# Two unread bf16 matmuls at the head of each attention step of TensorE

**Profile.** How to read it: one execution, slowest core, us unless ns; L and a number is a source line. 1 busy time by engine, 2 the same in 40 slices (tenths; PEclk the granted TensorE clock), 3 DMA queues, 4 the chain that set the end, 5 groups by cost and what they waited for, 6 DMA issues and landing times.

```text
span 627.4 us, 7512 instructions
## 1 busy us (share of the span) xinstructions
PE 431.4 (69%) x2157; PEld 271.2 (43%) x2157; DVE 427.7 (68%) x1050; ACT 264.9 (42%) x536; POOL 321.3 (51%) x313
## 2 busy tenths in 40 slices
PE   1999999904877877879787877789988885030000
PEld 1556657702424434434343433568777764030000
DVE  8999993184745656655589894477778788960294
ACT  0977771014356676765836355423212110020122
POOL 2677777478777777720000000007777777837312
PEclk9999996555557889786957666555555555555555
DMA  7200000000000000010000000020011111131002
GB/s 250 60 1 1 0 0 3 13 1 1 1 2 2 2 3 2 1 33 0 1 1 1 2 0 1 1 17 8 8 8 8 9 8 9 6 115 36 7 0 49
DMA packets 20528, 10.53 MB, mean 17 GB/s; under 512 B 15875, under 2 KB 19295, under 8 KB 20241
## 3 DMA queue, kind: packets, MB, share of 16 engines
q1 hardware_dynamic: 10449, 8.11, 4.5%
q0 software_dynamic: 9712, 1.91, 3.7%
q10 hardware_dynamic: 336, 0.18, 0.1%
HBM read 6.15 MB, written 3.93 MB: 16 GB/s over the span
## 4 chain that ended last, share of the span: by engine, by line
PE 36%; DVE 24%; POOL 15%; issue 13%; ACT 7%; DMA 2%; POOLq 1%; ACTq 0%; DVEq 0%
POOL last_edges L566 11%; PE ps L760 7%; PE ps L870 5%; PE ps L875 4%; PE ps L815 4%; POOL ends L624 3%; PE ps L740 3%; PE ps L864 3%; DVE negmax L1421 3%; PE ps L821 2%; DVE hot_lo L1518 2%; DVE adst_e L1509 2%; DVE big L1507 2%; PE ps L731 2%; PE ps L728 1%
## 5 line engine op out<-in xcount | busy, mean ns | idle before, releaser
L617 POOL DMA_INDIRECT state<-node_rows,src_idx x96 | 98.1, 1022 | 178.7 <-DMA node_rows<-tab 149.7
L606 POOL DMA_INDIRECT exchange<-lane_list,slot_i x104 | 105.0, 1010 | 32.2 <-issue 31.3
L1421 DVE TENSOR_REDUCE negmax<-ps 125x1 f32<-125x375 f32 x192 | 92.9, 540 | 36.9 <-PE ps L821 29.6
L566 POOL DMA_INDIRECT last_edges<-member x72 | 75.7, 1051 | 37.5 <-issue 21.6
L815 PE MATMUL ps<-big 64*125 64x375 bf16 x192 | 59.1, 408 | 10.5 <-ACT big L1019 8.4
L875 PEld LDWEIGHTS ps<-w2s,tok_x 128*125 128x125 f32 x192 | 47.4, 332 | 39.5 <-ACT tok_x L1051 22.3
L925 ACT ACTIVATE state<-ps 64x375 f32<-64x375 f32 x112 | 53.6, 478 | 15.8 <-PE ps L682 14.2
L875 PE MATMUL ps<-w2s,tok_x 128*125 128x64 f32 x192 | 43.7, 401 | 22.8 <-ACT tok_x L1051 22.1
L821 PE MATMUL ps<-big 64*125 64x375 bf16 x168 | 52.6, 416 | 8.6 <-DVE negmax L1421 8.2
L1019 ACT ACTIVATE big<-ps 125x1125 f32<-125x1125 f32 x40 | 44.5, 1111 | 23.7 <-PE ps L815 23.2
L870 PE MATMUL ps<-add_in,w1s 65*128 (+1 forms) x64 | 49.2, 882 | 0.0
(11 more groups left out here) (299 smaller groups left out, 878.1 us busy)
## 6 DMA issues: line engine op xcount, KB each, us to landing
exchange<-lane_list,slot_i POOLq DMA_INDIRECT x104
state<-node_rows,src_idx POOLq DMA_INDIRECT x96, 2.4
last_edges<-member POOLq DMA_INDIRECT x72, 2.1
big<-in_gat_dst SPq DMA_DIRECT2D x1, 1024.0 KB, 7.1
big<-in_gat_src SPq DMA_DIRECT2D x1, 1024.0 KB, 9.7
big<-maxT SPq DMA_DIRECT2D x64, 1.5 KB
upper_rows<-big SPq DMA_DIRECT2D x1, 843.8 KB
edge_rows<-big SPq DMA_DIRECT2D x1, 843.8 KB
```

Of the source, the lines that this page charges most:

```text
L566: pool.indirect_dma_start(out=last_edges, out_offset=bass.IndirectOffsetOnAxis(ap=tgt_slot_i[:, c:c + 1], axis=0), in_=tgt_val[:, c:c + 1] ...
L606: pool.indirect_dma_start(out=exchange, out_offset=bass.IndirectOffsetOnAxis(ap=slot_i[:, c:c + 1], axis=0), in_=lane_list[:, c:c + 1], in ...
L617: pool.indirect_dma_start(out=got[:, c, :], out_offset=None, in_=node_rows, in_offset=bass.IndirectOffsetOnAxis(ap=src_idx[:, c:c + 1], ax ...
L1421: v.tensor_reduce(negmax[0:P, t:t + 1, head], ps[0:P, bank + t, 0:L], AX, ALU.max, negate=True).then_inc(max_done, 1)
```

**Starting point.**

| | before |
|---|---|
| median of 3 runs | 628.36 us (624.47 to 629.42) |
| profiled execution, its own time | 629.27 us |
| span of that execution | 627.4 us |
| mean granted TensorE clock | 0.674 of full |
| PE (matmul) busy | 431.4 us, 69%, 2157 instructions |
| DVE (VectorE) busy | 427.7 us, 68% |
| ACT (ScalarE) busy | 264.9 us, 42% |
| POOL (GpSimd) busy | 321.3 us, 51% |
| chain that ended last, by engine | PE 36%, DVE 24%, POOL 15%, issue 13%, ACT 7% |

**Reference program.**

```python
h = tok(x)                                   # (8, 375, 64)
# attention of layernorm(h), N = 375, H = 8, head size 8
scores = einsum('bihd,bjhd->bhij', q, k) / sqrt(8) + col_bias[None, :, None, :]
attn = softmax(scores, -1)
h = h + einsum('bhij,bjhd->bihd', attn, v).reshape(B, N, D) @ Wo + bo
h = h + graph_gated_experts(layernorm(h))    # edges, top 2 of 4 experts
```

**Modification.** In every step of the turns that have a next batch (b = 0 to 6), except the first step of the first turn, TensorE runs two more bf16 matmuls. They stand right behind the wait for the exponentials and ahead of the first tile of line 815. Each multiplies the 128 x 128 bf16 identity with 375 columns of a constant and writes them to bank 3, the bank that the first transposed score tile then overwrites from its start. Nothing reads what they write. That is 55 steps and 110 matmuls.

```diff
@@ -806,6 +806,11 @@
                     if kind == "step":
                         here, there, pair = 64 * (k % 2), 64 * (1 - k % 2), k // 2
                         pe.wait_ge(exp_done, b * H + k + 1)
+                        if ahead and not (isinstance(b, int) and b + k == 0):
+
+                            for _ in range(2):
+                                pe.matmul(ps[:, 3, 0:L], eyeb[:, :], sel[:, 0, 0, :, :].rearrange("p a b -> p (a b)")[:, 0:L],
+                                          start=True, stop=True)
                         if isinstance(b, int) and b == 0 and k == 0:
                             pe.wait_ge(max_done, KT * H)
                         if k in (0, H // 2):
```

**After the run.** The edit cost 0.78% of the run time.

| | before | with the two matmuls |
|---|---|---|
| median | 628.53 us (624.31 to 632.38, 12 runs) | 631.92 us (628.56 to 633.88, 12 runs) |
| ratio to before, 95% interval | | 1.0078 (1.0051 to 1.0104) |
| profiled execution, span | 629.27 us, 627.4 us | 633.88 us, 632.1 us |
| mean granted TensorE clock | 0.674 (0.670 to 0.683 in 18 later runs) | 0.707 (0.705 to 0.714 in its 12 runs) |
| first to last exponentials of the attention | 209.1 us | 213.9 us |

What follows compares the result with a forecast made beforehand. Between 178 and 389 us a chain through TensorE (busiest), ScalarE's exponentials and VectorE's maxima was taken to bound the kernel. Added matmuls, 17.6 us, less 24 us from the clock gave -6.4 us: 622 us, range 604 to 643 us.

Steps and rivals of the forecast that it cites:

- The matmuls delay the transposed scores and with them the exponentials: TensorE, behind the wait for the exponentials: 110 added matmuls fill no idle time and cost 17.6 us at full clock.
- hiding only behind the maxima: Attention steps: the added matmuls can hide only where VectorE's maxima are what the step waits for; no size given.
- The clock would rise: TensorE, 200 to 390 us: a busy share about a tenth higher keeps full clock in two thirds of about 72 us.
- While TensorE is busy without a gap, as in those stretches, full clock would halve them.: Half-clock stretches, 200 to 390 us: full clock halves about 72 us, up to 36 us to win, 24 us expected back.
- The sum, 17.6 - 24 = -6.4 us: Whole kernel: matmul cost of 17.6 us less 24 us won back by the clock, giving 622 us.
- the falls come anyway: TensorE's clock: idle gaps before the wait stay open, matmuls cost 17.6 us or more, 645 us; slower by over 1%: 0.34.

**Why the prediction was wrong.**

The main cause of the outcome: the two matmuls have a price and a return of about the same size, and the price is a little larger. A turn is the eight steps of one batch. In the first seven turns, which have the matmuls, the price is 7 x 1.90 = 13.3 us, from turns at full clock in both traces (23.57 us before, 25.47 us after). The return is what is missing from that in the measured growth of these turns, 192.8 - 189.8 = 2.9 us before rounding, so 13.3 - 2.9 = 10.4 us, for 37.4 us less at half clock (80.2 to 42.8). That the return comes with the matmuls is shown by a kernel that held the step back by the same 0.4 us through a copy on ScalarE in place of the matmuls: there half-clock time did not shrink (100 us against 80) and the kernel took 649.4 us.

This split takes the price of a full-clock turn for all seven turns and rests on one execution of each kernel. In turns 0, 5 and 6 it was not measured: no trace has one of them at full clock, and VectorE has other work in 5 and 6. Turns 1 to 4 are alike in their work, and there the same split can be made, leaving those three turns out:

| turns 1 to 4 | us | at half clock, us | a full-clock turn, us | return, us, for each us less at half clock |
|---|---|---|---|---|
| before | 103.85 | 27.3 | 23.57 | |
| two matmuls (the change) | 105.92 | 10.2 | 25.47 | 0.32 |
| two, behind the scores | 101.08 | 3.4 | 24.84 | 0.33 |
| four matmuls | 107.91 | 0 | 26.95 | 0.35 |

For the change the last column is (4 x 1.90 - 2.07) / 17.1: the price in four turns, less what they grew by, over the half-clock time that went.

Point by point:

- The matmuls delay the transposed scores and with them the exponentials, forecast at 110 x 0.16 = 17.6 us for the whole. The direction was right and the size too high, by two errors that worked against each other. The pair takes 0.42 us and not 0.32, since it is 128 rows wide among tiles of 64 rows and ends their overlap; with the same matmuls on 64 rows a full-clock turn took 24.44 us in place of 25.47. But the delay reaches the next exponentials in full only in part of the steps. Three of the eight intervals of a turn hardly grew: in two of them ScalarE was busy with other work until the exponentials began, and in one TensorE waited for VectorE's maxima anyway. The prediction allowed for hiding only behind the maxima.
- The clock would rise. It did: 0.79 to 0.89 over the first seven turns, with TensorE busy for 83% of a full-clock turn in place of 78%. The share was sized too high: 37.4 of 80.2 us of half clock went away, 47%, where two thirds were forecast of about 72 us. (The windows from 200 to 390 us from which the 72 us were summed give 75.7.)
- "While TensorE is busy without a gap, as in those stretches, full clock would halve them." This is the step that failed. It priced a microsecond at half clock at 0.5 us of the kernel's time. Over the first seven turns the runs give 10.4 / 37.4 = 0.28 us with two matmuls, (7 x 3.38 - 4.9) / 62.7 = 0.30 with four, and (7 x 1.27 + 1.8) / 35.6 = 0.30 with the two moved behind the scores (a full-clock turn 3.38 and 1.27 us longer than before, the first seven turns 4.9 us longer and 1.8 us shorter, half-clock time less by 62.7 and 35.6 us). Turns 1 to 4 give 0.32 to 0.35. Without any change, three turns of the kernel before give 0.34 to 0.36: for one, 10.2 us at half clock made it 27.20 us instead of 23.57. With 0.5 us for each of the 37.4 us the sum of these turns would have been 13.3 - 18.7 = -5.4 us, so this price alone turned the sign. A stretch in which TensorE shows as busy throughout is still a chain that also goes through the exponentials (1.11 us each at either clock) and the maxima (0.54 us each). One interval between exponentials took 2.42 us at full clock and 4.03 us at half, 1.67 times as long. How the rest divides among the engines was not measured. The Trainium skill, "TensorE: Matmul & The Clock Gate", section "Terms", puts the penalty at about the throttled time times one minus the granted share, 0.5 us here for each; the runs show 0.28 to 0.36, and the measurement decides.
- The sum, 17.6 - 24 = -6.4 us, would with the measured sizes have been 13.3 - 10.4 = +2.9 us in these turns. The median grew by 3.4 us. In the profiled pair another 1.9 us lie in the last turn, which has none of the new matmuls but 14.2 us at half clock against 9.3 before. Whether the change causes that stays open: with four matmuls and with the moved ones that turn took the 19.3 us of before, with the delay alone and with 64 rows 21.2 and 21.1 us.
- The range, 604 to 643 us, held the 631.9 us, but it was wide enough for either sign. The outcome, slower by 0.8%, fell into the class within 1%, which had a chance of 0.2.
- The rival, "the falls come anyway", at 645 us: the falls did not come anyway. It named the side on which the time ended, and not the reason. Its time is near what the delay costs when the clock does not rise.

Moving the two matmuls behind the score tiles brought a full-clock turn down by 0.63 us, not by the whole 1.90 us: 630.7 us for the kernel, which against before is within the uncertainty. So the place behind the wait was a third of the price. The rest stayed with the pieces that follow on TensorE's queue: in that kernel, half of the intervals grew and the other half did not.

**What to carry to other kernels.**

Price time at half clock by two passes of the same loop body, one that ran at full clock and one that did not, from the trace at hand; here that gave 0.34 to 0.36 us for each microsecond at half clock before anything was changed, where 0.5 us was assumed. Filler matmuls (matmuls that nothing reads, added for the clock) pay only if they cost less on the path than the half-clock time they remove is worth at that price. Take their cost from a pass that is at full clock in both kernels, the same pass where they differ among themselves; that separates the price from the return. If the neighbours use half of the array's rows, a filler on all rows also takes their overlap away.

**What the runs showed of the hardware.**

- Two matmuls of 128 rows by 375 bf16 columns between tiles of 64 rows held the next tile back by 0.42 us at full clock and ended its overlap with the piece before; the same on 64 rows held it back by 0.33 us and let the tiles of the other 64 rows run beside them.
- Half-clock time in the first seven turns, in one execution of each kernel: 80.2 us with no extra matmul, 42.8 with two in a step, 17.5 with four, and 100.2 with the step held back by the same 0.4 us and no matmul added.
- A microsecond at half clock cost 0.34 to 0.36 us of the kernel's time in the turns of the kernel before, though TensorE was busy nearly throughout. The exponentials took 1.11 us at either clock.
- The granted clock of the whole kernel told before (0.668 to 0.683), two matmuls (0.705 to 0.714) and four (0.723 to 0.738) apart in every run, while the times of before and of two overlap from run to run (624.3 to 632.4 us and 628.6 to 633.9 us). It did not tell the delay alone (0.661 to 0.679) from before.
